# Attention block of a quantised transformer layer: x also loaded transposed, row scale and residual applied behind the values

## The edit

x is loaded a second time, transposed (`x_cols`), and the values use it as it is: since the values are linear in x and each row of the attention sums to one, the row's scale (1/std) and its shift are applied afterwards by VectorE, together with the residual (`add_values`), into `xs` in SBUF. The products that put x into the bank and the turns of normalised x are gone. The values are taken by blocks of 128 columns, three in one bank and the fourth in another. Weight chunks are loaded, signed and summed in another order, `sum_scale(0)` stands behind the first eight gate and up products, and many waits are carried by the instruction itself. The biases come in one load with Wk.

```diff
+PIECES = [(0, NT - 1), (NT - 1, NT)]
...
-LOAD_ORDER = (2, 1, 3, 0, 5, 4, 7, 6, 11, 8, 9, 10)
+LOAD_ORDER = (1, 0, 5, 4, 2, 3, 6, 7, 8, 9, 10, 11)
...
-        XNT_BANK = [bank[7], bank[5]]
         PT_BANK = [bank[1], bank[2], bank[3], bank[4]]
-        VALUE_BANK = [bank[0], bank[7]]
+        VALUE_BANK = [[bank[0], bank[5]], [bank[7], bank[0]]]
...
-            sp.dma_start(wkt[:], wk_in).then_inc(wk_loaded, 16)
+            sp.dma_start(wkb[:], wkb_in).then_inc(wk_loaded, 16)
             for c in range(CT):
                 sp.dma_start(ctxt[:, c, :], ctx_in[c]).then_inc(ctx_loaded[c], 16)
             sp.dma_start(wqt[:], wq_in).then_inc(wq_loaded, 16)
-            sp.dma_start(bqk[:], b_in).then_inc(b_loaded, 16)
             sp.dma_start(xs[:], x_in).then_inc(x_loaded, 16)
+            sp.dma_start(xt[:], xt_in).then_inc(xt_loaded, 16)
             for j in LOAD_ORDER:
...
+            def take_x_rstd():
+                nc.gpsimd.tensor_tensor(x_rstd[:], x_var_eps[:], minus_half[:], ALU.pow)._wait_ge(x_var_eps_done, 1).then_inc(x_rstd_done, 1)
+
+            def take_shift():
+                nc.gpsimd.tensor_tensor(shift[:], x_mean_var[:, :, 0], x_rstd[:], ALU.mult)._wait_ge(x_rstd_done, 1).then_inc(shift_ready, 1)
+
+            def take_x_base(t):
+
+                nc.gpsimd.tensor_scalar(x_base[:, t, :], xs[:, t, :], 1.0, shift[:, t:t + 1], ALU.mult,
+                                        ALU.subtract)._wait_ge(shift_ready, 1).then_inc(x_base_ready, 1)
 
             def normalise(i):
-                pool.wait_ge(inv_ready, i + 1)
                 nc.gpsimd.tensor_scalar(probs[:, i, :], probs[:, i, :], row_inv[:, i:i + 1], 1.0, ALU.mult,
-                                        ALU.mult).then_inc(probs_ready[i], 1)
-
-            split_x(0)
-            normalise_x(0)
-            normalise_x(1)
+                                        ALU.mult)._wait_ge(inv_ready, i + 1).then_inc(probs_ready[i], 1)
+
+            def take_rstd(t):
+
+                nc.gpsimd.tensor_tensor(rstd[:, t, :], var_eps[:, t, :], halves[:], ALU.pow)._wait_ge(var_eps_done, 2 * t + 2).then_inc(rstd_done, 1)
+
+            take_x_rstd()
+            take_shift()
+            take_x_base(0)
             normalise(1)
-            split_x(1)
-            take_rstd(RT, 0)
-            take_rstd(RT + 1, 1)
+            take_x_base(1)
+            take_rstd(0)
+            take_rstd(1)
...
-            def residual(t):
-
-                pe.wait_ge(x_hi_ready, t + 1)
-                if t == 1:
-
-                    pe.wait_ge(xnt_ready[0], 1)
-                nc.tensor.matmul(VALUE_BANK[t][:], ident_r[:], x_hi[:, t, :], start=True, stop=False)
-                pe.wait_ge(x_lo_ready, t + 1)
-                nc.tensor.matmul(VALUE_BANK[t][:], ident_r[:], x_lo[:, t, :], start=False, stop=False)
-
-            def values(t, lo, hi):
-
-
-                pe.wait_ge(xnt_ready[t], 1)
-                for i in range(lo, hi):
-                    pe.wait_ge(pt_ready[i], 1)
-                cols = slice(lo * P, hi * P)
+            def values(t, i):
+
+                if t == 0 and i == 0:
+                    pe.wait_ge(xt_loaded, 16)
+                piece = i // (NT - 1)
+                if t == 0 and piece == 1:
+                    pe.wait_ge(exp_done, 3)
+                if t == 1 and piece == 1:
+
+                    pe.wait_ge(x1_ready[0], 1)
+                pe.wait_ge(pt_ready[i], 1)
+                cols = slice(i * P, (i + 1) * P)
                 for n in range(NT):
-                    mm = nc.tensor.matmul(VALUE_BANK[t][:, cols], xnt[:, t, n, :], pt[:, n, cols],
-                                          start=False, stop=(hi == NT and n == NT - 1))
-                if hi == NT:
-                    mm.then_inc(values_done, 1)
+                    mm = nc.tensor.matmul(VALUE_BANK[t][piece][:, cols], xt[:, n, t * P:(t + 1) * P], pt[:, n, cols],
+                                          start=(n == 0), stop=(n == NT - 1))
+                if i + 1 in (NT - 1, NT):
+                    mm.then_inc(values_done[t], 1)
...
-                    pe.wait_ge(x1_ready[i], 1)
+                    pe.wait_ge(x1_ready[1], 2 - i)
...
-            residual(0)
-            turn_xn(0)
+            pe.wait_ge(ident_ready, 2)
+            pe.wait_ge(consts_ready, 4)
+
             turn_probs(0)
-            turn_xn(1)
             turn_probs(1)
-            values(0, 0, 1)
+            values(0, 0)
             turn_probs(2)
+            values(0, 1)
             turn_probs(3)
-            values(0, 1, 2)
-            values(0, 2, 3)
-            values(0, 3, 4)
-            residual(1)
-            values(1, 0, 2)
-            values(1, 2, 4)
+            values(0, 2)
+            values(0, 3)
+            for i in range(NT):
+                values(1, i)
             keep_warm(3, UP_BANK[0][0])
-            sum_scale(0)
             turn_input(0, 0)
...
+            sum_scale(0)
             project(3, GATE, HI)
...
             take_exp(0)
             take_exp(1)
             take_exp(2)
-            store_xnt(0)
             take_exp(3)
+            store_pt(1)
             sum_abs(1)
-            store_xnt(1)
             store_pt(3)
             take_sign(1)
-            sum_abs(2)
+            take_sign(0)
             sum_abs(0)
-            store_x1(0)
-            take_sign(0)
             store_input_hi(0, 0)
             store_input_hi(0, 1)
             take_sign(5)
             take_sign(4)
+            store_input_hi(1, 0)
+            store_input_hi(1, 1)
+            sum_abs(2)
             take_silu(0)
-            store_input_hi(1, 0)
             take_silu(1)
-            store_input_hi(1, 1)
             sum_abs(4)
...
+            def add_values(t, piece):
+
+                if piece == 0:
+                    dve.wait_ge(x_base_ready, t + 1)
+                lo, hi = PIECES[piece]
+                cols = slice(lo * P, hi * P)
+                nc.vector.scalar_tensor_tensor(xs[:, t, cols], VALUE_BANK[t][piece][:, cols], x_rstd[:, t:t + 1],
+                                               x_base[:, t, cols], ALU.mult, ALU.add)._wait_ge(values_done[t], piece + 1).then_inc(x1_ready[t], 1)
+
+            def take_stats(t, piece):
+                lo, hi = PIECES[piece]
+                nc.vector.bn_stats(stats[:, t, piece, :], xs[:, t, lo * P:hi * P])._wait_ge(x1_ready[t], piece + 1).then_inc(stats_done, 1)
...
-            take_stats(1, xs[:, 1, :])
             for t in range(RT):
-                take_mean(t, t)
+                take_x_stats(t)
             for t in range(RT):
-                take_var(t, t)
+                take_x_mean(t)
+            take_x_var()
 
             take_max(0)
             take_max(1)
             invert(0)
+            normalise(0)
             take_max(2)
-            normalise(0)
             invert(1)
             take_max(3)
+            store_pt(0)
             invert(2)
-            store_pt(0)
             normalise(2)
             invert(3)
             normalise(3)
-            store_pt(1)
             store_pt(2)
-            sum_abs(3)
-            take_row_stats(0)
-            take_mean(RT, 0)
-            take_var(RT, 0)
+            for piece in range(2):
+                add_values(0, piece)
+                take_stats(0, piece)
+            take_mean(0)
+            take_var(0)
             centre(0)
             find_input_max(0)
             set_input_unit(0)
@@ -860,26 +799,28 @@
             round_input(0, 1)
             dequantise_input(0, 0)
             dequantise_input(0, 1)
-            take_row_stats(1)
-            take_mean(RT + 1, 1)
+            for piece in range(2):
+                add_values(1, piece)
+                take_stats(1, piece)
             store_input_lo(0, 0)
+            take_mean(1)
+            store_input_lo(0, 1)
+            take_var(1)
             centre(1)
-            take_var(RT + 1, 1)
-            store_input_lo(0, 1)
             find_input_max(1)
-            store_x1(1)
             set_input_unit(1)
             invert_input_unit(1)
+            set_input_step(1)
             round_input(1, 0)
-            set_input_step(1)
             round_input(1, 1)
             dequantise_input(1, 0)
+            dequantise_input(1, 1)
+            sum_abs(3)
             store_scale(0)
-            dequantise_input(1, 1)
-            sum_abs(7)
             multiply(0)
             store_input_lo(1, 0)
             store_input_lo(1, 1)
+            sum_abs(7)
             sum_abs(6)
             multiply(1)
```

More of the change, by code:

```diff
@@ L62, in xattn_ffn @@
     ctx_in = nc.dram_tensor("ctx_t", [CT, P, N], F32, kind="ExternalInput").ap()
-    wk_in = nc.dram_tensor("wk_t", [P, CT, D], F32, kind="ExternalInput").ap()
+    xt_in = nc.dram_tensor("x_cols", [P, NT, ROWS], F32, kind="ExternalInput").ap()
+    wkb_in = nc.dram_tensor("wk_b", [P, CT * D + 2], F32, kind="ExternalInput").ap()
     wq_in = nc.dram_tensor("wq_t", [P, CT, D], F32, kind="ExternalInput").ap()
```

(152 more changed lines are left out.)

34 lines of the change are left out of this document (2 added, 32 removed).

## What the kernel has to compute

```python
def _xattn(teacher_logits, teacher_features, Wq, bq, Wk, bk):
    query = einsum('bnc,dc->bnd', teacher_features, Wq) + bq
    key = einsum('bnc,dc->bnd', teacher_features, Wk) + bk
    attention = softmax(einsum('bnd,bmd->bnm', query, key), axis=-1)
    return einsum('bln,bmn->blm', teacher_logits, attention)

def _quant_weight_1b(w): return sign(w) * mean(abs(w))
def _quant_act(x):                      # groups of 64
    s = clip(max(abs(xg), -1), EPS, None)
    return round(clip(xg * (127 / s), -127, 127)) * (s / 127)
def _bitlinear(x, w): return _quant_act(x) @ _quant_weight_1b(w).T

# x (4,512,512), features (4,512,256), w1, w2 (2048,512), w3 (512,2048), all float32
x = x + _xattn(_layernorm(x), features, Wq, bq, Wk, bk)
n = _layernorm(x)
x = x + _bitlinear(silu(_bitlinear(n, w1)) * _bitlinear(n, w2), w3)
```

## Baseline

| | us |
|---|---|
| median of 3 runs | 85.32 |
| the profiled execution's own time | 85.9 |
| its span on the slowest core (core 6) | 84.4 |
| TensorE matmuls busy | 75.8 (90%) |
| VectorE busy | 58.6 (69%) |
| ScalarE busy | 56.3 (67%) |
| GpSimd busy | 10.6 (13%) |
| spans of the eight cores | 81.0 to 84.4 |

### One profiled run, no edit

The page is one execution under the profiler, slowest core; times in us unless marked ns, Lnnn a source line. Parts: engine busy times, 40 slices in busy tenths (PEclk is TensorE's granted clock), DMA queues, the critical chain, the costliest instruction groups (busy, mean ns, idle before and its releaser), DMA issues.

```text
span 84.4 us, 1495 instructions; the slowest of 8 cores (81.0 to 84.4 us)
## 1 busy us (share of the span) xinstructions
PE 75.8 (90%) x360; PEld 60.9 (72%) x360; DVE 58.6 (69%) x132; ACT 56.3 (67%) x65; POOL 10.6 (13%) x23
## 2 busy tenths in 40 slices
PE   3986996589999999999999999999999999999900
PEld 3933742489988998888888888888888888888600
DVE  0000398895848989979948993989984996993440
ACT  3300406895999789599979999754999796932000
POOL 4100088893003003000000000000000000000000
PEclk9999999888888889999999999999999999999999
DMA  0968999999997059910499998900000000000132
GB/s 3 195 159 269 319 322 338 315 330 342 373 330 295 27 159 420 377 43 0 62 381 423 268 291 167 369 39 0 8 0 0 0 0 0 0 0 0 53 113 86
DMA packets 3175, 14.50 MB, mean 172 GB/s; under 512 B 480, under 2 KB 1248, under 8 KB 1632
## 3 DMA queue, kind: packets, MB, share of 16 engines
q1 hardware_dynamic: 3168, 14.42, 52.8%
HBM read 13.89 MB, written 0.52 MB: 171 GB/s over the span
## 4 chain that ended last, share of the span: by engine, by line
PE 75%; DMA 8%; DVE 3%; ACT 3%; issue 3%; SPq 2%; DVEq 1%; ACTq 0%
PE bank L366 36%; PE bank L396 18%; PE bank L319 10%; DMA xs<-x_rows 8%; PE bank L381 4%; ACT probs L541 3%; PE bank L406 2%; PE bank L298 2%; DVE nmax L652 2%; PE bank L348 1%; SPq L215 1%; DVE stats L669 1%; PE bank L291 1%; DVEq L69 1%; SPq L217 1%
## 5 line engine op out<-in xcount | busy, mean ns | idle before, releaser
L525 ACT ACTIVATE sign<-raw 128x2048 fp32r<-128x2048 f32 x12 | 22.6, 1911 | 0.0
L366 PE MATMUL bank<-sign,in_hi 128*128 128x512 f32 x64 | 17.5, 406 | 0.0
L366 PE MATMUL bank<-sign,in_lo 128*128 128x512 f32 x64 | 17.2, 399 | 0.0
L366 PEld LDWEIGHTS bank<-sign,in_lo 128*128 128x128 f32 x64 | 11.9, 189 | 2.6
L366 PEld LDWEIGHTS bank<-sign,in_hi 128*128 128x128 f32 x64 | 11.9, 193 | 2.4
L535 ACT ACTIVATE raw<-raw 128x2048 f32<-128x2048 f32 x5 | 9.6, 1915 | 0.0
L646 DVE TENSOR_REDUCE abs_sums<-raw 128x1 f32<-128x2048 f32 x4 | 9.1, 2275 | 0.0
L319 PE MATMUL bank<-pt,xnt 128*128 128x128 f32 (+1 forms) x48 | 9.0, 351 | 0.0
L396 PE MATMUL bank<-sign,hid_hi 128*128 128x512 f32 x32 | 9.0, 402 | 0.0
L396 PE MATMUL bank<-sign,hid_lo 128*128 128x512 f32 x32 | 8.7, 399 | 0.0
L767 DVE TENSOR_TENSOR hid<-bank,silu 128x512 f32<-128x512 f32 x8 | 5.5, 687 | 4.6 <-PE bank L366 4.6
(11 more groups left out here) (76 smaller groups left out, 98.9 us busy)
## 6 DMA issues: line engine op xcount, KB each, us to landing
raw<-w_t SPq DMA_DIRECT2D x12, 1024.0 KB, 8.5
ctxt<-ctx_t SPq DMA_DIRECT2D x2, 256.0 KB, 4.3
xs<-x_rows SPq DMA_DIRECT2D x1, 512.0 KB, 7.2
out<-outs SPq DMA_DIRECT2D x4, 128.0 KB, 2.1
wkt<-wk_t SPq DMA_DIRECT2D x1, 128.0 KB, 2.9
wqt<-wq_t SPq DMA_DIRECT2D x1, 128.0 KB, 5.5
bqk<-b_qk SPq DMA_DIRECT2D x1, 1.0 KB, 5.4
```

What stands on the lines that cost most here:

```text
L366: mm = nc.tensor.matmul(UP_BANK[u % 2][y][:], (in_hi, in_lo)[part][:, t, k, :], sign[NCH * y + c][:, k * CH:(k + 1) * CH], start=(k == 0 a ...
L525: nc.scalar.activation(sign[j][:], raw[j % RING][:], ACT.Sign).then_inc(signed[j], 1)
```

## A guess before measuring

TensorE's attention values and the gate and up products were taken to bound the kernel; 4.8 us idle against 2.6 us gained, 2.2 us late, gave 87.6 us (85.4 to 90.2), slower by over 2% at 0.62.

## On the chip

Slower: a run takes 4.2% more time than it did.

| | before | after |
|---|---|---|
| median, us | 85.32 (84.91 to 86.08) | 89.39 (88.31 to 95.94) |
| ratio after / before | | 1.042, 95% interval 1.029 to 1.055 |
| profiled execution's own time, us | 85.9 | 89.23 |
| its span on the slowest core, us | 84.4 (core 6) | 87.7 (core 1) |
| TensorE matmuls busy, us | 75.8 | 75.1 |

The kernel is 4% slower. TensorE does slightly less work and stands idle for longer.

The account below looks back on a forecast made before the run.

Parts of the forecast that it names:

- The head start: Before the gate and up products: they start at about 28.2 instead of 30.8 us, a gain of 2.6 us.
- The first tile's values: Early attention on TensorE: the first tile's values should end about 1.8 us sooner.
- the first half ready to be turned: VectorE's stretch from the first tile's values to the first transposable half: estimated 4.4 us instead of 5.1 us.
- The chain from the last turn of the quantised rows to the second silu: Copy 0.5, sum 2.1, mean product and scale 0.5, table load 1.3, two silus 1.4: together 5.8 us.
- The pause: TensorE ahead of the fourth unit's gate product: idle for 4.8 us, with one product of 0.95 us to do.
- The net delay of 2.2 us: At the fourth unit's gate product: 4.8 us idle against 2.6 us gained, so 2.2 us late.
- The clock: TensorE at the pause: a pause that long may cost clock as well; no size was given.
- nothing later makes it up: TensorE after the fourth unit's gate product: nothing later has slack to make up the 2.2 us.

## Looking back

### Why the prediction of a slower kernel was right, and where it was short

**The main cause.** The kernel works in units, each with a gate and an up product for one tile and 512 hidden columns; silu of a unit frees its gate bank for the unit after the next. Scale 0, the scale of the gate weights, which the first silu needs, is made too late. It hangs on the absolute sum of gate chunk 2, which stands on ScalarE behind the copy of the last turned half, and on a mean product that stands on TensorE behind the eighth gate or up product. The next gate product, the fourth unit's, needs the bank that the second silu drains. From the first product to that one it is 7.9 us before (core 2: 29.64 to 37.53 us) and 13.0 us after (core 1: 28.07 to 41.07 us), and the pause also costs clock. With the new order of loads, signs, sums, scale and silus put into the kernel before, attention untouched, the kernel took 93.3 us against 85.52; with the attention rebuilt in the old order it took 85.87 us. So the order is the cause, not the rebuild and not the second load of x. The order of the loads was not tried alone, but with it left as in the kernel after, moving one sum and keeping the clock up brought back 3.2 of the 3.8 us.

**The head start, forecast as 2.6 us: right in kind, 0.5 us too small.** The products started at 28.07 us on the slowest core where they had started at 30.76. On cores 0 to 3 the medians of the two profiles are 29.8 and 26.7 us, a gain of 3.1 us; the slowest core of before was one with a granted clock of 0.81, so these are the better pair. The first tile's values, forecast to end 1.8 us sooner, ended about 2.1 us sooner there (near 23.1 and 21.0 us; the second is an estimate, a third of the way through the run of 48 value products). From the first tile's values to the first half ready to be turned 4.4 us were forecast for VectorE instead of 5.1; it took 4.1 us (about 22.4 to 26.5 us).

**The chain from the last turn of the quantised rows to the second silu, forecast as 5.8 us: right.** It ran from 35.07 us to the end of the second silu at 40.83 us, 5.76 us: copy, sum of 2.0 us, mean product, scale, a table load of 1.28 us and two silus. The Trainium skill, "ScalarE: Activation LUTs", section "What ACT_TABLE_LOAD costs", gives 1283 ns for such a load; the trace agrees with 1.28 us. The load began only at 38.26 us, behind the scale (38.02 to 38.18 us), though ScalarE had been idle since its sum ended at 37.37 us, so it stands on the path in full.

**The pause, forecast as 4.8 us: right, a little small.** TensorE stood idle for 1.63 and 3.09 us, 4.72 us, and with the mean product between the two waits (0.37 us) the way from the first product to the fourth unit's gate product grew by 5.1 us. The net delay of 2.2 us that was forecast for that product came as 2.2 us on the slowest cores, from about 38.9 to 41.07 us; on cores 0 to 3 it is 2.0 us, 5.1 lost less 3.1 gained. That the net came out so close is in part luck: 0.5 us more was gained (3.1 for 2.6) and 0.3 us more lost (5.1 for 4.8) than forecast.

**The clock, named as a possible cost but put at zero in the sum: this is the step that failed.** The granted clock fell from 1.00 to 0.50 around the pause, and the 24 matmul instructions behind it took 7.1 to 8.1 us. With idle products in the same pause, equally long, they took 5.85 us and the kernel 87.57 us instead of 89.39. The term is worth about 1.8 us (1.3 to 2.3 core by core); added to the 87.6 us of the forecast it gives the measured time. The Trainium skill, "TensorE: Matmul & The Clock Gate", section "Part 1: The HAM clock gate (the "warmup" mystery)", says that the engine's clock is held at 1.2 GHz by default and that activity releases it; here the fall to 0.50 (1.2 GHz) in or just behind the idle time, and the return to 1.00 while TensorE worked, agree.

**That nothing later makes it up: right.** TensorE's last product ended at 80.03 us before and at 84.40 us after on the slowest cores, 4.4 us later, close to the 4.1 us by which the first up product of the fourth unit was late (44.59 and 48.73 us).

**The sum as measured**, from cores 0 to 3 of both profiles: 3.1 us gained ahead of the products, 5.1 us lost up to the fourth unit's gate product, 1.7 us for the 24 instructions that run in part at half clock (7.4 against 5.7 us): 3.7 us of the 4.1 between the medians. The rest isn't assigned. What it brings that many waits are now carried by the instructions themselves was not tried alone.

**Only part of it is mended by moving the sum.** With the one sum in ScalarE's idle 2.28 us ahead of the copies of the second tile's turned halves the kernel took 87.92 us: TensorE's wait for the sum was gone, but 3.09 us for table load and silus stayed, and the clock still fell on seven of eight cores. With idle products over that rest as well it took 86.45 us, where the kernel after took 89.62 on the same chip.

### What to carry to other kernels

When work is moved out of an early stage, follow each scalar that a later stage needs back to its last input: here one sum of 2 us, put behind a copy, held the busiest engine through a bank that could not be drained. Look for the engine's idle time just ahead (2.28 us here) and put the sum there, and make the scale, the table load and the first silu early enough together. Price a pause of TensorE like these (3.1 and 4.7 us) twice, as the idle time and as the slow products behind it (about 1.8 us here); where the pause can't be avoided, idle products into a free bank took away the second part (5.85 us for the 24 instructions on all eight cores).

### What was not expected of the hardware

- A pause of 3.1 us already cost as much clock as one of 4.7 us: with the sum moved alone the 24 matmul instructions behind it took 7.2 to 8.5 us on seven cores, and 5.85 us on the eighth, which ran the same program. After 4.7 us of pause they took 7.1 to 8.1 us on all eight.
- A shorter wait cost clock on one core only: with the attention rebuilt in the old order TensorE waited 2.30 us for VectorE on core 1 and its granted clock was 0.50 from about 29 to 32 us, while five cores that waited 2.45 us at the same place kept 1.00.
- In the profile of before, cores 6 and 7 were granted 0.81 from about 15 to 32 us and cores 4 and 5 from about 12 to 18 and from 25 to 30 us, while cores 0 to 3 had 1.00; the second tile's 16 value products took 4.20 us on core 6 and 3.6 us at full clock. The Trainium skill, "TensorE: Matmul & The Clock Gate", section "Part 1: The HAM clock gate (the "warmup" mystery)", tells of a peak-current limit that takes a whole die to 13/16 of its clock once three of its cores run dense matmuls. The value, 0.81, and that it stayed on one die fit; that cores 4 and 5 had 1.00 from 19 to 24 us, inside a fall that lasted 18 us without a break on cores 6 and 7, does not fit a fall of the whole die at once. In the profile after no core was granted 0.81 between 2 and 36 us.
